# A graph layer on one core: indices issued eight pairs ahead, slot lists spread over more loops, a copy and two rows moved

**Trace summary.** One profiled execution on the slowest core, in us unless ns is written; L12 is line 12 of the kernel. 1 busy time (PEld: TensorE's weight loads), 2 busy tenths in 40 slices (PEclk: granted clock), 3 DMA queues, 4 the chain that ended last, 5 costly groups with the idle time before them and its releaser, 6 DMA issues.

```text
span 1048.5 us, 26883 instructions
## 1 busy us (share of the span) xinstructions
PE 871.4 (83%) x6056; PEld 736.4 (70%) x6056; DVE 912.5 (87%) x3133; ACT 804.9 (77%) x2447; POOL 687.2 (66%) x967
## 2 busy tenths in 40 slices
PE   3888888788885488889888988999989898899886
PEld 1566666666664377777777777888878787788875
DVE  8898999999997389999999999888878888888887
ACT  2788887888887377877787877888878887788884
POOL 4665666665651476777776776777767777677773
PEclk9999999999998599999999999999999999999999
DMA  3577777777763356666665666666655666566663
GB/s 107 195 260 249 244 251 252 257 264 241 246 252 138 93 154 157 165 161 158 160 162 155 163 162 158 169 163 170 166 149 164 166 164 169 160 165 166 165 170 89
DMA packets 199431, 188.66 MB, mean 180 GB/s; under 512 B 21529, under 2 KB 172433, under 8 KB 199375
## 3 DMA queue, kind: packets, MB, share of 16 engines
q1 hardware_dynamic: 182991, 154.43, 47.6%
q0 software_dynamic: 16384, 33.59, 13.6%
HBM read 111.04 MB, written 76.89 MB: 179 GB/s over the span
## 4 chain that ended last, share of the span: by engine, by line
issue 38%; PE 27%; POOL 18%; DMA 6%; DVE 5%; ACT 5%; POOLq 1%; ACTq 0%; DVEq 0%
POOL a_h L868 18%; PE p_q L749 9%; PE p_rank L705 8%; DMA a_h<-h_rows,a_idx 6%; PE p_hT L737 4%; ACT n_q L659 3%; PE p_tab L726 2%; PE p_tab L1031 1%; ACT a_off L980 1%; DVE t_left L801 1%; DVE t_slots L799 1%; PE p_rank L1040 1%; PE p_q L1013 1%; PE p_tab L1040 1%; PE p_tab L1034 1%
## 5 line engine op out<-in xcount | busy, mean ns | idle before, releaser
L868 POOL DMA_INDIRECT a_h<-h_rows,a_idx x512 | 492.8, 963 | 215.3 <-issue 165.5
L974 ACT ACTIVATE a_T<-p_tab 128x512 f32<-128x512 f32 x256 | 152.6, 596 | 97.8 <-PE p_tab L1034 89.3
L1031 PE MATMUL p_tab<-ident,a_h 128*128 128x128 f32 x512 | 105.9, 289 | 75.3 <-DMA a_h<-h_rows,a_idx 71.3
L1013 PE MATMUL p_q<-a_res,a_hot 128*98 128x132 f32 x1024 | 159.0, 278 | 7.8 <-DVE a_res L935 5.3
L1013 PEld LDWEIGHTS p_q<-a_res,a_hot 128*98 128x98 f32 x1024 | 140.1, 165 | 34.1 <-DVE a_mean L929 9.9
L749 PE MATMUL p_q<-q_w,n_hT 128*128 128x128 f32 (+1 forms) x784 | 110.6, 285 | 63.5 <-ACT n_q L659 57.5
L980 ACT ACTIVATE a_off<-iota_f,place_col 128x98 f32<-128x98 f32 x512 | 161.8, 367 | 0.0
L670 ACT ACTIVATE n_h<-n_x,n_bias,n_rstd 128x128 f32<-128x128 f32 (+1 forms) x392 | 160.4, 485 | 0.3 <-POOL n_bias L572 0.3
L749 PEld LDWEIGHTS p_q<-q_w,n_hT 128*128 128x128 f32 (+1 forms) x784 | 100.0, 193 | 83.1 <-ACT n_q L659 69.2
L1023 PE MATMUL p_hT<-a_q,a_T 98*128 98x128 f32 x1024 | 157.6, 276 | 0.7 <-ACT a_T L974 0.7
L1023 PEld LDWEIGHTS p_hT<-a_q,a_T 98*128 98x128 f32 x1024 | 136.6, 193 | 1.6 <-ACT a_T L974 1.1
(11 more groups left out here) (118 smaller groups left out, 1632.6 us busy)
## 6 DMA issues: line engine op xcount, KB each, us to landing
a_q<-q_rows SPq DMA_DIRECT2D x256, 98.0 KB
a_x<-in_x SPq DMA_DIRECT2D x255, 98.0 KB
out<-a_out SPq DMA_DIRECT2D x255, 98.0 KB
n_x<-in_x SPq DMA_DIRECT2D x48, 512.0 KB, 4.2
h_rows<-n_h SPq DMA_DIRECT2D x48, 512.0 KB, 5.1
q_rows<-n_q SPq DMA_DIRECT2D x48, 512.0 KB, 5.7
a_h<-h_rows,a_idx POOLq DMA_INDIRECT x512
n_x<-in_x SPq DMA_DIRECT2D x1, 424.0 KB
```

The lines of the kernel that those rows point to most:

```text
L868: pool.indirect_dma_start(a_h[:, b, j, :], None, h_dram, bass.IndirectOffsetOnAxis(ap=a_idx[:, b, j:j + 1], axis=0)).then_inc(sa_h[b], 16)
L974: act.activation(a_T[:, bh % 2].rearrange("p a b -> p (a b)"), p_aT[bh % 2][:], ACT.Relu).then_inc(sa_Tc, 1)
L1013: last = pe.matmul(p_sum[0:BUCKET, j * W:(j + 1) * W], a_hot[:, bp, j, :], a_res[:, c, j, :], start=True, stop=True)
L1031: pe.transpose(p_aT[bh % 2][:, j * 128:(j + 1) * 128], a_h[:, bh, j, :], ident[:])
```

**Starting point.**

| what | value |
|---|---|
| median of 3 runs | 1043.9 us |
| the profiled execution, its own time | 1050.22 us |
| its span in the trace | 1048.5 us, granted clock 0.98 |
| busy over the span: PE, DVE, ACT, POOL | 83%, 87%, 77%, 66% |
| sorting stage, 200 to 310 us (110 us): PE, DVE, ACT, POOL busy | 89.25, 101.25, 90.22, 69.53 us |
| between the stages, 340 to 350 us (10 us): PE, DVE busy | 0.47, 6.99 us |
| pairs with squeezing, 400 to 500 us (100 us): PE, DVE, ACT, POOL busy | 89.75, 97.98, 79.39, 72.89 us; 75 POOL instructions |
| pairs without, 800 to 1000 us (200 us): PE, DVE, ACT, POOL busy | 180.17, 165.28, 162.17, 146.96 us; 153 POOL instructions |
| one gather on POOL (L868), mean of 512 | 963 ns |
| one round of drawing eight slots (L799, L801) | MAX8 0.56 us, load 0.09 us, replace 0.54 us; the next starts 1.25 us after |

**Computes.**

```python
h = relu(layernorm(x))                       # eps 1e-5
q = (h[src] @ qW).reshape(-1, 4, 32)
k = (h[dst] @ kW).reshape(-1, 4, 32)
v = (h[dst] @ vW).reshape(-1, 4, 32)
att = exp(clip(einsum('ehd,ehd->eh', q, k), -10, 10))
norm = segment_sum(att, src, 50000)[src]
res = (att / (norm + 1e-8))[:, :, None] * v
out = x + segment_sum(res.reshape(-1, 128), src, 50000)
```

**Change tried.** The statistics of a group now come ahead of VectorE's copy of the projected rows. ScalarE scales six rows ahead of its second transposed copy and two behind it, where it scaled four and four. Indices are written eight pairs ahead, where it was six. The slots of fields 1 to 3 are drawn at half the rate, a quarter of a round for each pair, over 20 turns of the loop where it was 12; eight rounds of field 1 are done before the first pair.

```diff
--- before.py
+++ after.py
@@ -69,8 +69,10 @@
     PIECE = 4096.0
     ROUNDS = SLOTS // 8
     LOOPS = NP // DEEP
-    SQUEEZE = (1, 5, 9, 13)
-    assert all(hi - lo == 2 * ROUNDS // DEEP for lo, hi in zip(SQUEEZE, SQUEEZE[1:]))
+    EARLY = 8
+    SQUEEZE = (1, 5, 13, 21)
+    AHEAD = 8
+    assert all(2 * (hi - lo) == ROUNDS - (0 if n else EARLY) for n, (lo, hi) in enumerate(zip(SQUEEZE, SQUEEZE[1:])))
     NO_NODE = 1 << 20
     ROUND = 1.5 * (1 << 23)
     FULL = E // 128
@@ -622,9 +624,6 @@
                 b, ranked = g % GB, g < NG
                 if ranked:
                     count(g)
-                if dense(g - 3):
-                    keep(g - 3)
-                if ranked:
                     rank(g)
                     if g + 2 < NG:
                         hot(g + 2)
@@ -634,6 +633,8 @@
                     for j in range(EG):
                         last = dve.bn_stats(n_stats[0:parts, b, j, :], n_x[0:parts, b, j, :])
                     last.then_inc(sn_stats, 1)
+                if dense(g - 3):
+                    keep(g - 3)
                 if ranked:
                     put(g)
 
@@ -665,8 +666,8 @@
                     act.activation(n_q[0:parts2, b2, 4:EG, :],
                                    p_q[0:parts2, :].rearrange("p (r d) -> p r d", d=D), ACT.Copy).then_inc(sn_qv, 1)
 
-                def norm(half):
-                    for j in range(4 * half, 4 * half + 4):
+                def norm(lo, hi):
+                    for j in range(lo, hi):
                         act.activation(n_h[0:parts1, b1, j, :], n_x[0:parts1, b1, j, :], ACT.Identity,
                                        bias=n_bias[0:parts1, b1, j:j + 1],
                                        scale=n_rstd[0:parts1, b1, j:j + 1]).then_inc(sn_h, 1)
@@ -683,12 +684,12 @@
                 if dense(g1):
                     need(act, sn_hout[b1], 16 * (g1 // GB))
                     act.wait_ge(sn_bias, g1 + 1)
-                    norm(0)
+                    norm(0, 6)
                 if dense(g2):
                     turn(1)
                     keep()
                 if dense(g1):
-                    norm(1)
+                    norm(6, EG)
                 if dense(g2) and g2 + 3 >= NG:
                     keep_last()
 
@@ -886,12 +887,21 @@
 
             def squeeze(m, b, f, m0):
 
-                if b % 2 == 0:
+                if b % 4 == 0:
                     dve.max(t_top[:], t_row[:, f]).then_inc(st_top, 1)
-                else:
+                elif b % 4 == 1:
                     dve.match_replace(t_row[:, f], t_top[:], t_row[:, f], 0.0).then_inc(st_left, 1)
-                    dve.tensor_copy(t_slots[:, f, bass.ds((m - m0) * (4 * DEEP) + b // 2 * 8, 8)],
+                    done = 0 if f > 1 else 8 * EARLY
+                    dve.tensor_copy(t_slots[:, f, bass.ds((m - m0) * 16 + (done + b // 4 * 8), 8)],
                                     t_top[:]).then_inc(st_slots, 1)
+
+            def squeeze_early():
+
+                for r in range(EARLY):
+                    dve.max(t_slots[:, 1, 8 * r:8 * r + 8], t_row[:, 1]).then_inc(st_top, 1)
+                    dve.wait_ge(st_top, ROUNDS + r + 1)
+                    dve.match_replace(t_row[:, 1], t_slots[:, 1, 8 * r:8 * r + 8], t_row[:, 1], 0.0).then_inc(st_left, 1)
+                    dve.wait_ge(st_left, ROUNDS + r + 1)
 
             def step(m, b):
                 k, c = DEEP * m + b, b % 2
@@ -939,6 +949,7 @@
                                       ALU.mult).then_inc(sa_res, 1)
 
             columns(0)
+            squeeze_early()
             for k in range(DEEP):
                 step(0, k)
             for f, (lo, hi) in enumerate(zip(SQUEEZE, SQUEEZE[1:]), 1):
@@ -984,7 +995,7 @@
                     act.activation(a_hot[:, bh].rearrange("p a b -> p (a b)"),
                                    a_off[:, bh % 2].rearrange("p a b -> p (a b)"), ACT.Relu, scale=-1.0,
                                    bias=one_col[:]).then_inc(sa_hot, 1)
-                mi, bi, ki = later(m, b, 6, DEEP)
+                mi, bi, ki = later(m, b, AHEAD, DEEP)
                 if there(ki, NP):
                     need(act, sa_T, ki - DEEP + 1)
                     act.activation(a_idx[:, bi, :], dst_col[:, bass.ds(2 * ki, 2)], ACT.Copy).then_inc(sa_idx, 1)
@@ -993,12 +1004,12 @@
                 act.wait_ge(s_dst, f + 1)
                 act.wait_ge(s_placed, f + 1)
             filled(0)
-            attend(act, step, first=-6, pauses=[(f * LOOPS // FIELDS - 1, filled) for f in range(1, FIELDS)])
+            attend(act, step, first=-AHEAD, pauses=[(f * LOOPS // FIELDS - 1, filled) for f in range(1, FIELDS)])
 
         def attend_tensor(pe):
             def slots_of(f):
 
-                pe.wait_ge(*((st_slots, ROUNDS * f) if f else (st_top, ROUNDS)))
+                pe.wait_ge(*((st_slots, ROUNDS * f - EARLY) if f else (st_top, ROUNDS)))
                 need(pe, sa_mean, DEEP * SQUEEZE[f] - 1 if f else 0)
                 pe.transpose(p_slots[f > 0], t_slots[:, f, :], ident[:]).then_inc(s_slotT, 1)
                 pe.wait_ge(s_pay, f + 1)
```

**Effect.** The kernel now needs 2.8% less time.

The changed kernel takes 1014.67 us, the median of 4 runs (1013.35 to 1015.64), beside 1043.55 us for the kernel before: a ratio of 0.9721, 95% interval 0.9692 to 0.9751, 29 us less.

The account below looks back on a forecast made before the run. It took TensorE and ScalarE to close the sorting loop, VectorE to be nearly full in squeezed pairs, and GpSimd to bound later pairs. Gains of 9 + 4 + 2 = 15 us gave 1029 us, 8 times in 10 between 1018 and 1040.

Parts of the forecast that it names:

- Sorting: Sorting stage: the moved copy lets VectorE run earlier but does not shorten the 6.30 us group loop; nothing counted.
- The feared delay: Sorting: next projection awaits moved copy, 0.5 us in each of 48 groups, 24 us, kernel 1053 us; chance of slower 0.05.
- Squeezed pairs: The 96 pairs (256 us) while slot lists are squeezed: GpSimd's waits for indices worth up to 14 us, 9 taken.
- The pairs behind the squeeze: The other 430 us of pairs: GpSimd's waits for indices worth up to 7 us, 4 taken.
- GpSimd is the bound there: After the squeeze: 228 gathers or so, with 76.6 us of issue, nearly fill 300 us; index waits are 4.8 us.
- The start and the early rounds: Start of pairs: first gathers lose some 2 us less; eight early rounds, 10 us, fit VectorE's 12.35 us wait.

**Why the prediction was too high by 14 us.**

**The main cause.** The kernel became 29 us faster, from 1043.55 to 1014.67 us, mainly because ScalarE writes each pair's indices eight pairs ahead instead of six. With that alone the kernel took 0.9787 of the time before, 22 us less; with all the rest of the change and the indices left at six it took 0.9997, no less than before. The slot lists drawn at half the rate brought the rest, some 6.5 us: added to the eight pairs alone, they took the kernel from 0.9787 to 0.9725.

**How it works.** In one step of its loop ScalarE copies the transposed rows of the pair that is three steps ahead, and behind that copy it writes the index of the pair that is six ahead. So between the writing of an index and the copy of its rows there are three steps, in which the rows must be gathered, landed and transposed. With five ahead there are two, and the ring can be read off a timeline: 0.97 us from the index to the first gather, 1.25 us to the second, 3.30 us until TensorE takes the rows, 0.73 us to ScalarE's copy and 1.52 us to the next index, 7.77 us for two pairs. The mean over all pairs of that kernel was 3.82 us a pair, a ring of 7.6 us, and it took 1342.77 us (one run). Over three steps 7.6 us is 2.54 us a pair, just above the 2.50 us that GpSimd needs for two gathers 1.25 us apart. The ring also varies: with five ahead, the distances over two pairs run from 7.0 to 9.8 us. So with six ahead the ring and the gathers took turns at setting the pace: in the kernel before, 120 of 247 distances between pairs were within 0.05 us of 2.50 us, the others longer, and the mean was 2.66 us. Over four steps the ring is 1.9 us a pair, and so seven ahead, with the rest of the change, already took 1017.03 us.

**Sorting: nothing gained, as predicted, but not free.** The prediction gave nothing to VectorE's moved copy and ScalarE's six rows, since TensorE's stream and ScalarE's turn and copy close the loop of a group. An ordinary group stayed at 6.29 us. At three places where TensorE has less to do, a group of 5.59 us became one of 6.01 us, and the whole stretch of 49 groups took 1.6 to 2.1 us more in all five traces with the sorting changes than in the three without them. Put alone into the kernel before, the sorting changes had a ratio of 1.0033 (1.0019 to 1.0047), 3 us more; whether the whole 3 us are this, the runs do not say. Taking them out of the changed kernel left it at 0.9725 beside 0.9721, with intervals of 0.2% to 0.3% to either side that could hide 2 us. The feared delay, the next projection waiting 0.5 us in each group for the moved copy, did not come. VectorE drifted ahead of TensorE: its count of ranks (e_count) started 0.43 us ahead of the projection that waits for ScalarE before, and 1.95 us ahead after. The next projection found its bank free, and the other one waited 1.17 us for ScalarE as before.

**Squeezed pairs: the spread was too small.** The prediction took 9 us for the 96 pairs that are squeezed in the kernel before, from GpSimd's marked waits for indices (10.9 us in 200 us). Between the profiled executions these pairs took 15.0 us less (258.6 to 243.6 us, from the starts of the gathers). With eight pairs ahead alone they took 250.0 us, 8.6 us less, about the 9 us; the other 6.4 us came with the halved rate of drawing slots, which the prediction saw take 0.31 us a pair from VectorE but to which it gave no time of its own. With eight ahead and the dense squeeze VectorE was busy 215.80 of 220 us and fell some 7 us behind the gathers, but from 380 to 600 us no gather waited longer than 0.3 us. What the dense squeeze cost shows in gathers that last over 0.965 us: 93 of 479 between 378 and 990 us, where the whole change has 48 of 485. Over all 512 gathers the time above 0.94 us each is 13.1 us there and 7.6 us with the whole change.

**The pairs behind the squeeze: the step that failed.** The prediction read 76.6 us of issue time in 300 us ahead of the gathers as GpSimd's own work, and so found the 300 us nearly full and gave 4 us. The step that failed is "GpSimd is the bound there". An undisturbed gather has 0.30 us of issue; the 220 rows had 0.35 us on average, 10.6 us too much in all. About 7 of these were waits for indices, ahead of first gathers of a pair and under the name issue: one such gather, with 0.70 us of issue, started 0.96 us after ScalarE had begun its index, and no pair behind the eighth has less. The other 3 us were two second gathers, 1.4 and 1.6 us late, with no wait of the program ahead of them. With the marked part of 2.4 us (4.8 less 8 times 0.30 us), waits for indices make some 10 of the 15 us by which the 228 gathers of these 300 us exceeded 1.25 us each. The rest, some 2 us, are gathers that lasted up to 1.2 us instead of 0.94. All of these started while VectorE was at its a_out, the sum of two tiles in SBUF; no run changed that alone. With the indices earlier the longest issue time is 0.3 us, and between the profiled executions the pairs from the 105th on took 19.7 us less (400.8 to 381.2 us); with eight ahead alone they took 382.0 us.

**The late second gathers.** The trace of every kernel with five or six ahead has four of them, in pairs 57, 107, 157 and 207, each 3.86 to 3.88 us behind its own pair's index, 6.3 us in all before. With the whole change there is none. With eight ahead alone there is one, in pair 107, whose first gather came 1.15 us behind its index; in the other three pairs the index was over 2.5 us old. So they are part of what the longer lead gives back. A second gather that starts more than 3.88 us behind its index anyway would show nothing of this delay, so it may be hidden and not gone; what it is stays open.

**The start and the early rounds: right.** Two us were given to the first gathers; the first eight pairs took 2.3 us less. The eight rounds of drawing slots ahead of the first pair, 10 us, fit into what VectorE had waited: its idle time there fell from 12.35 to 2.33 us, and its first product came 0.36 us later.

These three parts, 15.0, 19.7 and 2.3 us, make 37 us; that is the difference of the two profiled executions, of which the one before was 6.7 us above its median, so each part may be too large. By the medians the prediction was 14 us short of the gain.

The spread of the slot lists was worth some 4 us with six ahead as well: the kernel with the sorting changes alone took 1045.60 us, and with the spread added 1041.11 us. With six ahead the cost of the sorting changes and the gain of the spread nearly cancel, and that is why the whole change with six ahead stands at 0.9997.

**What to carry to other kernels.**

Where one engine writes addresses, a second fetches with them and the first must later take up the result, count the ring: add up the pieces from a timeline, divide by the number of loop steps between the address and its use, and compare with the slowest engine's own time a step. Here two steps for a ring of 7.6 us cost in nearly every step (3.82 us a pair); three steps, 2.54 us against 2.50, looked just enough and still cost in about half of them, since the ring varies; four steps were enough but for 0.4%. Idle time put down to issue is an engine's own only up to its least value in undisturbed rows. Take the excess over that as a wait for something, and look up when the operand of that very instruction was written: the index just ahead of a late gather can be that of the next pair.

**What the runs showed of the hardware.**

An undisturbed indirect gather of 128 rows keeps GpSimd busy for 0.94 us and lets the next start after 1.25 us. With indices five pairs ahead, TensorE began on the rows of the pair that was followed only 3.30 us after its second gather had started, and had waited for them until then. The Trainium skill, Perfetto Trace Analysis, section Summary: the profiler window per engine type, says that for a transfer issued this way the profiler reports the time until its descriptors are made, and that the data's movement is hidden. By that rule, the trace agrees: 0.94 us on the engine, 3.30 us to use.

Some gathers keep GpSimd busy for longer, and they go with one instruction of VectorE, a_out, which adds two tiles in SBUF. Between 378 and 990 us, 61 of 459 gathers in the kernel before and 48 of 485 in the changed one last over 0.965 us, and every one of them starts 0.03 to 0.27 us after an a_out has started. Where that is some 0.1 us, the gather lasts 1.13 to 1.14 us on average; no gather without a_out beside it lasts over 0.95 us. This is a coincidence in time; no run took a_out away. One such gather, from the kernel before with indices eight pairs ahead and nothing else changed:

```profile
483.97 0.41 DVE L913 TENSOR_TENSOR a_out<-a_mean,a_x 98x256 f32<-98x256 f32 x1
484.06 1.14 POOL L868 DMA_INDIRECT a_h<-h_rows,a_idx  x1 [0.30 <-issue]
```

VectorE's e_one, which reads two tensors in SBUF, lasts until shortly after the end of GpSimd's e_unit when the two overlap. Before, in the group at 201 us:

```profile
200.27 1.89 POOL L548 TENSOR_TENSOR e_unit<-e_hot,unit_b 128x1024 bf16<-128x1024 bf16 x1 [0.70 <-DVE e_hot L586]
...
201.67 0.78 DVE L606 TENSOR_TENSOR e_one<-ranks_b,e_row 128x512 bf16<-128x512 bf16 x1
```

It ends at 202.45 us, 0.29 us after e_unit. In the changed kernel it starts earlier against e_unit (205.39 against 204.44 us), lasts 1.22 us instead of 0.78, and ends at 206.61 us, 0.28 us after it. Between 60 and 310 us, in 80 groups of the two kernels, it lasts from 0.41 to 1.69 us and ends 0.27 to 0.32 us after e_unit wherever the two overlap. The shortest starts just ahead of the end of e_unit, in the changed kernel:

```profile
128.92 1.89 POOL L550 TENSOR_TENSOR e_unit<-e_hot,unit_b 128x1024 bf16<-128x1024 bf16 x1
...
130.72 0.41 DVE L608 TENSOR_TENSOR e_one<-ranks_b,e_row 128x512 bf16<-128x512 bf16 x1
```

So the 0.42 us of idle time that VectorE had in a group came back as 0.44 us of "busy" time, and a busy share of 97% in the sorting stage (106.89 of 110 us, after the change) is no sign of a full VectorE. The Trainium skill, GPSIMD Engine Reference, section 1 Specifications, says that GpSimd shares its SBUF interfaces with VectorE and contends with its instructions that have two SBUF inputs; these rows fit that rule, though no run here took e_unit away to prove it.
